# The path for ranked rows written out for all 32 units on every engine, in place of a written-out start and a loop

### What does this kernel compute?

```python
u = user_table[uid]
cur = jnp.concatenate([mat_table[mid], cat_table[cat]], axis=1)
hist = jnp.concatenate([mat_table[historical_mid], cat_table[historical_cat]], axis=2)
cur_e = jnp.broadcast_to(cur[:, None, :], hist.shape)
comb = jnp.concatenate([cur_e, hist, cur_e - hist, cur_e * hist], axis=2)
h = jax.nn.sigmoid(comb @ lau_w1 + lau_b1)
h = jax.nn.sigmoid(h @ lau_w2 + lau_b2)
aw = (h @ lau_w3 + lau_b3)[..., 0]
masked = jnp.where(mask == 1, aw, NEG)
scores = jax.nn.softmax(masked, axis=-1) * maskf
lau = jnp.einsum('bt,bte->be', scores, hist)
hmean = jnp.einsum('bt,bte->be', maskf, hist) / jnp.sum(maskf, axis=1, keepdims=True)
x = _bn(jnp.concatenate([u, cur, lau, hmean], axis=-1), bn0_g, bn0_b)
x = leaky_relu(_bn(x @ mlp_w1 + mlp_b1, bn1_g, bn1_b), 0.1)
x = leaky_relu(_bn(x @ mlp_w2 + mlp_b2, bn2_g, bn2_b), 0.1)
return x @ mlp_w3 + mlp_b3
```

### What was edited?

The plan for ranked rows now has as many written-out units as it has units (`peel=S`, 32), so its loop has nothing left to do and is not emitted, on any of the five engines. The transfers of SyncE keep their order: the second store still stands after the 32nd tick. GpSimd writes out 32 units in place of 4. With the loop the register arithmetic for columns and wait counts leaves this path, since each becomes a constant. The general path stays a written-out start of 4 units and a loop (GpSimd's too now starts with 4, as before).

```diff
--- before.py
+++ after.py
@@ -51,7 +51,7 @@
 
 
 SORTED = Plan(units=S, halves=1, tiles=(range(0, 4), range(4, 7), range(7, 10), range(10, 13)),
-              by_product=(2, 2, 2, 2), windows=firsts(WIDTHS), peel=8, ring=4, pairs=2)
+              by_product=(2, 2, 2, 2), windows=firsts(WIDTHS), peel=S, ring=4, pairs=2)
 GENERAL = Plan(units=2 * S, halves=2, tiles=tuple(range(4 * a, 4 * a + 4) for a in range(4)),
                by_product=(1, 2, 2, 2), windows=firsts([[P] * G] * 4), peel=4, ring=2, pairs=1)
 MOST = max(SORTED.by_product)
@@ -377,9 +377,10 @@
                 tick(At(plan, 0, t))
                 if then is not None:
                     then(t)
-            with eng.Fori(peel // BODY, quarters // BODY) as i:
-                for j in range(BODY):
-                    tick(At(plan, i, j))
+            if peel < quarters:
+                with eng.Fori(peel // BODY, quarters // BODY) as i:
+                    for j in range(BODY):
+                        tick(At(plan, i, j))
             for t in range(quarters, quarters + LAG):
                 tick(At(plan, 0, t))
 
@@ -429,10 +430,13 @@
                         sp.dma_start(rows, cat_small[W * g:W * (g + 1), h, :].rearrange("s (k c) -> s k c", c=W))\
                           .then_inc(cat_stored, 16)
                 sp.wait_ge(cat_stored, 16 * G * 2)
-            for t in range(4 * plan.peel):
+            for t in range(4 * SINCE[1] if plan.halves == 1 else 4 * plan.peel):
                 tick(At(plan, 0, t))
             if plan.halves == 1:
                 store(1, SINCE[1], S)
+                for t in range(4 * SINCE[1], 4 * S):
+                    tick(At(plan, 0, t))
+                return
             with sp.Fori(4 * plan.peel // BODY, 4 * plan.units // BODY) as i:
                 for j in range(BODY):
                     tick(At(plan, i, j))
@@ -494,8 +498,10 @@
                         gather(pool, hist[:, t.slot, u, E:D], cat_table, idx_ring[:, t.slot, 1, u:u + 1],
                                gathered[t.slot][a])
 
-            for n in range(BODY // 4):
+            for n in range(min(plan.peel, plan.units)):
                 unit(0, n)
+            if plan.peel == plan.units:
+                return
             with pool.Fori(1, 4 * plan.units // BODY) as i:
                 for j in range(BODY // 4):
                     unit(i, j)
@@ -1031,7 +1037,7 @@
 
 
         HALF_SHIFTS = [range(0)] * 3 + [range(half, half + 1) for half in range(2 * BITS)]
-        assert len(HALF_SHIFTS) == PACK < SPREAD < TURN < 4 * (SORTED.peel - SORTED.ring) + 8
+        assert len(HALF_SHIFTS) == PACK < SPREAD < TURN < 4 * (SINCE[1] - SORTED.ring) + 8
 
         def prepare(dve, chain, tok_group):
 
```

### What did one profiled run look like?

One profiled execution on the slowest core, in us unless ns is written; L12 is line 12 of the kernel. 1 busy time (PEld: TensorE's weight loads), 2 busy tenths in 40 slices (PEclk: granted clock), 3 DMA queues, 4 the chain that ended last, 5 costly groups with the idle time before them and its releaser, 6 DMA issues. The chain is left out here.

```text
span 913.6 us, 22995 instructions
## 1 busy us (share of the span) xinstructions
PE 810.4 (89%) x7403; PEld 638.8 (70%) x7403; DVE 631.0 (69%) x2148; ACT 443.1 (48%) x1460; POOL 624.1 (68%) x662
## 2 busy tenths in 40 slices
PE   3778998999999997999899998999899989999971
PEld 2466777877777775877677776777677767777431
DVE  8588998867777675777577676777577767766251
ACT  4125554455555553555455554555455545555310
POOL 6487777777777777777777777777777777750001
PEclk9879999999999999999999999999999999999985
DMA  7232222233333224222222232322332322220000
GB/s 170 28 43 34 37 33 35 36 37 38 37 38 36 36 37 39 37 36 36 38 37 39 36 39 36 38 38 36 39 38 35 38 37 37 37 21 2 1 0 0
DMA packets 45637, 33.05 MB, mean 36 GB/s; under 512 B 17965, under 2 KB 35245, under 8 KB 45485
## 3 DMA queue, kind: packets, MB, share of 16 engines
q0 software_dynamic: 18944, 19.31, 21.4%
q1 hardware_dynamic: 26397, 11.50, 5.2%
q10 hardware_dynamic: 144, 0.41, 0.1%
HBM read 31.07 MB, written 0.11 MB: 34 GB/s over the span
## 5 line engine op out<-in xcount | busy, mean ns | idle before, releaser
L477 POOL DMA_INDIRECT hist<-in_L_rec_mat_table,idx_ring x416 | 428.6, 1030 | 137.8 <-issue 126.5
L847 ACT ACTIVATE t<-ps_z,z_bias 128x102 f32<-128x102 f32 (+12 forms) x1024 | 257.9, 362 | 257.3 <-PE ps_z L620 257.1
L620 PE MATMUL ps_z<-hist_t,w_row 128*128 128x102 f32 (+12 forms) x2048 | 254.1, 278 | 44.3 <-issue 42.7
L620 PEld LDWEIGHTS ps_z<-hist_t,w_row 128*128 128x128 f32 x2048 | 239.8, 193 | 54.0 <-issue 52.0
L1131 DVE TENSOR_SCALAR one_hot<-cat_rows,cat_id 125x256 bf16<-125x256 f16 x1024 | 214.8, 296 | 10.7 <-issue 5.9
L1176 DVE SCALAR_TENSOR_TENSOR w_row<-w_raw,cur_t,w_base 128x256 f32<-128x256 f32 x512 | 211.4, 473 | 0.9
L676 PEld LDWEIGHTS ps_hist<-cat_part,one_hot 125*128 125x128 bf16 x2048 | 175.1, 100 | 45.0 <-issue 33.9
L662 PE MATMUL ps_z<-t,w_sb 128*128 128x403 f32 (+3 forms) x512 | 206.1, 526 | 0.0
L477 POOL DMA_INDIRECT hist<-in_L_rec_cat_table,idx_ring x160 | 170.6, 1066 | 48.8 <-issue 48.5
L676 PE MATMUL ps_hist<-cat_part,one_hot 125*128 125x192 bf16 x2048 | 192.8, 248 | 2.8 <-ACT hist_t L858 2.1
L1116 DVE TENSOR_REDUCE hist<-ps_hist 128x128 f32<-128x384 f32 x128 | 71.1, 555 | 115.6 <-PE ps_hist L676 92.8
(11 more groups left out here) (168 smaller groups left out, 404.1 us busy)
## 6 DMA issues: line engine op xcount, KB each, us to landing
cat_rows<-cat_slots SPq DMA_DIRECT2D x128, 62.5 KB
hist<-in_L_rec_mat_table,idx_ring POOLq DMA_INDIRECT x416, 3.4
hist<-in_L_rec_cat_table,idx_ring POOLq DMA_INDIRECT x160, 2.6
mw<-in_L_rec_mlp_w SPq DMA_DIRECT2D x1, 768.0 KB
w_raw<-in_L_rec_lau_w SPq DMA_DIRECT2D x1, 512.0 KB, 5.7
mw<-in_L_rec_mlp_w SPq DMA_DIRECT2D x1, 512.0 KB
tok_raw<-in_r_mask ACTq DMA_DIRECT2D x1, 400.0 KB, 3.2
tok_raw<-in_r_historical_mid SPq DMA_DIRECT2D x1, 400.0 KB, 4.1
```

The lines of the kernel that those rows point to most:

```text
L477: pool.indirect_dma_start(dst, None, table[:, :], bass.IndirectOffsetOnAxis(idx, axis=0)).then_inc(done, 16)
L620: last = pe.matmul(ps_z1[z.two][m][:, at:at + width], w_row[:, z.two, g, m * P:(m + 1) * P], hist_t[:, z.pair, g, first:first + width], st ...
L847: last = act.activation(t1[:, z.two, m, at:at + width], ps_z1[z.two][m][:, at:at + width], ACT.Tanh, scale=0.5, bias=z1_bias[:, m, bass.ds ...
```

### How long did it take before?

| | us |
|---|---|
| median of 3 runs (lowest, highest) | 919.0 (918.58, 920.36) |
| the profiled execution, its own time | 916.08 |
| its span in the profile | 913.6 |
| busy: TensorE products / weight loads | 810.4 (89%) / 638.8 (70%) |
| busy: VectorE / ScalarE / GpSimd | 631.0 (69%) / 443.1 (48%) / 624.1 (68%) |
| GpSimd before a gather of `hist`, idle for no cause that the profile shows | 175.0, in 574 gaps, the longest 0.3 |
| GpSimd before such a gather, idle for `ps_pool` (a free slot of the ring) | 0.3, once |
| TensorE before turning `hist`, idle for a gather | 6.3, in 5 gaps |
| item gather, from issue to landing | 3.4 (median) |

### Did it help?

The kernel now needs 3.0% less time.

| | before | written out |
|---|---|---|
| median, us (lowest to highest, runs) | 919.23 (918.58 to 920.36, 4) | 892.13 (889.39 to 893.67, 4) |
| ratio to before, 95% interval | | 0.9701 (0.9673 to 0.9729) |
| the profiled execution: own time / span | 916.08 / 913.6 | 893.67 / 891.6 |
| product that pools the 7th unit, at | 252.66 | 257.00 |
| from there to that of the 31st unit | 594.48 | 569.15 |

The kernel is 27.1 us (3.0%) faster. Between the two profiled executions the 24 units that had been in the loop gave 25.3 us; the 7th unit came 4.3 us later, and the end took 1.0 us less, so that the spans differ by 22.0 us. The delay of the 7th unit is there already at the 4th (4.5 us), in code that is the same in both kernels: up to there TensorE waited 9.7 us for gathers in place of 6.3 us.

What follows compares the result with a forecast made beforehand. TensorE was taken to bound the kernel; 24 units at 23.70 us in place of 24.77 us save 25.7 us, all on the path that sets the end: 919.0 - 25.7 = 893.3 us, predicted as 893.5 us, range 889.5 to 900.

Steps and rivals of the forecast that it cites:

- The pace of a unit: On TensorE, all 24 units from the loop run at the written-out 23.70 us, 568.8 us in all, 25.7 us less.
- the points where the body starts again: On TensorE, part of the loop's excess lies there: the unit across such a point takes 26.93 us.
- register arithmetic on VectorE: Before VectorE's instructions, which feed TensorE, it makes up the rest of the loop's excess; no separate size given.
- The gathers: GpSimd's stream stays put, last gather landing at 817.0 us; about 4 us of slack left, gain not much above 29 us.
- The way to the other side: Straight code makes engines wait for instructions: 1.5 us per unit on TensorE, 36 us, end at 929 us; slower given 0.03.

### Why was the prediction right, and what it left out?

**The main cause.** The kernel became 27.1 us faster (892.1 us against 919.2 us) because TensorE no longer stands at restarts of the loop, its own and VectorE's, nor waits for VectorE's columns picked through registers. The 24 units that had been in the loop took 569.2 us in place of 594.5 us in the profiles. Of the 25.3 us, about 19 us belong to the five points where the body of 16 ticks started again, and about 6 us to the columns. Both parts were shown by leaving one thing in: with TensorE alone in the loop the kernel took 911.9 us, and the five restarts cost 24.0 us in the profiled execution, which was 4.6 us over that median; with VectorE alone in the loop it took 913.6 us, with 12.8 us for restarts and 6.2 us for columns. With ScalarE, GpSimd and SyncE in loops the 24 units took 568.9 us in the profiled execution, as if all was written out; but that execution (888.4 us) was 9 us under the median of 897.4 us, so some 5 us of the gain could belong to these three loops, and that stays open. Twice the body, hence two restarts in place of five, took 908.6 us against 918.6 us.

**The pace of a unit.** The prediction took 23.70 us from the written-out ticks of the kernel before and multiplied by 24. All units of the changed kernel but a few that wait for a gather have this pace, so the term, 568.8 us, came out at 569.2 us (572.3 us in a second profile, where gathers were waited for).

**The split of the loop's excess.** The prediction named the points where the body starts again, and register arithmetic on VectorE. Both are there. It showed one unit across such a point, 26.93 us against 23.96 us inside the body; the unit behind it loses time too, so that this restart cost 3.9 us. With VectorE in the loop but at fixed columns a unit took 23.70 us in place of 23.96 us, so it is the picking of columns, and not the waits on counts in registers, that cost 0.26 us a unit. It costs that because of its place: once a unit TensorE's next products start 0.1 us after VectorE's chain from a product of TensorE over `pooled_t` to `w_row` ends, though VectorE is busy only 69% of the time.

**The costs do not add.** In the profiles TensorE's loop alone cost 24.0 us and VectorE's alone 19.1 us, and all loops together 25.3 us. The clock blurs this, as it fell behind four restarts with TensorE alone in the loop and behind one in each of the others. A restart without the lower clock cost 2.6 us with TensorE alone in the loop, 2.0 to 2.7 us with VectorE alone and 2.9 to 3.9 us with all: less than the sum, since all engines restart at the same tick and their idle times lie over each other. The medians say the same: with one of the two left in the loop only 5 to 7 us of the 27 us were gained (913.6 and 911.9 us against 918.6 us).

**What a restart is.** The prediction left that open. At a restart, where the loop's body starts again, an engine idles with nothing to wait for, 2.2 to 2.7 us on TensorE and 3.4 to 6.6 us on VectorE in the kernel before, and the DMA queues that carry instructions are busier just then. Their lines in the 8 us across the first restart (345 to 353 us), and in 8 us without one (400 to 408 us; packets, MB, share):

```profile
q14 instruction: 5, 0.04, 3.0%
q8 instruction: 2, 0.03, 1.6%
```

```profile
q8 instruction: 1, 0.02, 1.0%
```

Over the whole execution the kernel before moved 81 packets on the one queue and 71 on the other, and the changed one

```profile
q8 instruction: 62, 1.02, 0.5%
q14 instruction: 47, 0.39, 0.1%
```

so the longer program was fetched in fewer packets. With TensorE alone in the loop it was 71 and 47, with VectorE alone 62 and 68, and with ScalarE, GpSimd and SyncE in loops 62 and 61: restarts of these three bring packets too, and TensorE had no idle time for them in that profile. The Trainium skill tells of such a stall in its page "Runtime: NRT & Kernel Launch", section "Instruction fetch mechanics": instructions come in sequentially ahead of their execution, and a jump to a place outside the held blocks has to wait for a DMA fetch. The traces agree: in the kernel before, the queues moved 7 or 8 packets in 8 us at each of the five restarts, against one elsewhere, and the added packets and the idle time both go away with the loop of that engine. That the fetch is what the engine waits for is read from this coincidence; no run changed the fetch alone.

**The clock, which the prediction left out.** Behind an idle time at a restart TensorE's granted clock could fall to the lower of its two levels. In the profile of the kernel before this happened behind one restart of five, the one that cost 6.5 us, as the mean clock there (fourth column, 0.69) shows:

```profile
353.00:357.00 4.00, 4.00 (x35) 0.69 0.33 31
```

So the rows that the sum was taken from held little of it. With TensorE alone in the loop it happened behind four of five, which cost 4.3 to 6.2 us each where the one without it cost 2.6 us; behind three of the four, 16 products took 3.3 to 3.7 us in place of 2.0 us. It varies from one execution to the next, and with it the time: of 19 executions of the kernel before on one chip, those with a mean clock of 0.974 had spans of 912.1 to 913.5 us, and the one with 0.960 had 922.1 us. The eight executions of the changed kernel had 0.972 to 0.977. That the medians moved by 27.1 us and not by 25.7 us fits this, but the difference of 1.4 us is within the interval and isn't shown to come from there. The spans of the two profiled executions differ by only 22.0 us, since that of before was 3 us faster than its median and that of the changed kernel 1.5 us slower.

**The gathers.** The prediction said that GpSimd's stream would not move, so that its last rows would land at 817.0 us, about 4 us ahead of their use. The limit was named rightly and its place was not: the last gather was issued at 820.4 us and at 822.2 us in the two profiles of the changed kernel, against 813.6 us before, and 1.9 us were left in the first. In five other kernels, with some or all engines in loops, the last gather came between 809.4 and 818.6 us, so its place varies by itself; whether the faster consumers shift it as well is not settled. What the prediction didn't compare is the pace of the two. The first gather of the 9th unit and that of the 32nd in the kernel after are

```profile
240.27 0.95 POOL L481 DMA_INDIRECT hist<-in_L_rec_mat_table,idx_ring  x1 [0.30 <-issue]
...
798.25 0.94 POOL L481 DMA_INDIRECT hist<-in_L_rec_mat_table,idx_ring  x1 [0.30 <-issue]
```

which is 24.3 us for the 18 gathers of a unit; in a second profile of it they take 24.1 us, in the kernel before (240.06 to 791.66 us) 24.0 us. Before, TensorE's 24.77 us a unit let GpSimd's lead grow with every unit, to the 29.8 us of slack at the end. Now TensorE, at 23.70 us, gains about half a microsecond on the gathers in each unit and eats up the lead that they had gained by the first units: from the issue of a unit's last item gather to the turning of its tiles it is 18.0 us at the 8th unit and 5.7 us at the 32nd. So a late gather is felt, and the 24 units took 3.5 us more than 568.8 us in one profile and 0.3 us more in the other. That the measured time came so close to the predicted one is partly luck: the lead lasted just to the end.

**The way to the other side.** Waits for instructions in the longer straight code were given 36 us at worst. They did not show: in a unit that waits for no gather TensorE's only gap is 0.66 us, at the product that waits for `w_row`, the same as in the written-out ticks before.

### What carries over to other kernels?

Look at the period of a unit inside a loop's body, across its restart, and in the written-out part, on the engine that bounds: the three numbers price the loop before it is touched. A restart cost microseconds on TensorE and on VectorE here, and where all engines restart at the same tick, leaving the loop on one of the two keeps most of its cost; a longer body saves restarts, here for somewhat less than in proportion. When the bounding engine is sped up by some per cent, compare its new period with that of the stream that feeds it (here 23.70 us against 24.0 to 24.3 us), not only the slack that was left.

### What was not expected of the hardware?

An idle time of 2.3 to 3.3 us on TensorE was sometimes followed by the lower clock and sometimes not: 2.35 us without it and 2.48 us with it, in the kernel with TensorE alone in the loop, but 2.73 us and 2.70 us without it in the kernel before. So a restart has no fixed price: 2.6 us or 4.3 to 6.2 us with TensorE in the loop, and 5.5 us each in the kernel with only two. VectorE's gap at a restart was 3.2 us on average with VectorE alone in the loop, 2.6 us of the path for each, and up to 6.6 us with all engines in it.
